# RWKV block: one argument for all exponentials of the recurrence, and Silu for the gate in every pair

## The edit

The gate is ScalarE's Silu in every pair, one VectorE product per gate falls away, and the factor 0.5 in the folded W2 becomes 1. The recurrence computes one argument z = before + w - k instead of two: exp(-relu(z)) and exp(-relu(-z)) serve the carries as before, and the output's ratio is divided through by the weight of the old sums, so that they enter unmultiplied and the fresh term is exp(CAP - relu(CAP - u - w - z)), with a cap at 40. VectorE's stage 1 has one operation in place of two and stage 5 one in place of two; ScalarE's Relus and exponentials of an item cover three tiles of 512 columns each instead of four. Two small constants are made in the opening.

```diff
--- before.py
+++ after.py
@@ -102,7 +102,8 @@
     return SPLIT_AT[("u", raw[1], 0) if raw[0] == "w1" else ("u", raw[1], 3) if raw[0] == "w3" else raw]
 
 
-WK = 12
+WK = 11
+CAP = 40.0
 SLOTS = 3
 HIDB = 4
 
...
@@ -189,9 +190,9 @@
         xt = sb("xt", [P, KT, 2 * N + 1])
         raw = [sb(f"raw{i}", [P, C])[:, :] for i in range(4)]
         hidb = [raw[i] for i in range(HIDB)]
-        z = sb("z", [P, 2, N])
-        e = sb("e", [P, 4, N])
-        e_one, e_two = e[:, 0:2, :], e[:, 2:4, :]
+        z = sb("z", [P, N])
+        e = sb("e", [P, 3, N])
+        near, kept, fresh = (e[:, i, :] for i in range(3))
         attf = sb("attf", [P, N])
         pab = sb("pab", [P, 3, N + 1])
         with ExitStack() as early:
...
@@ -1089,22 +1084,16 @@
                 bank = gamma[(j + 2) % 3] if piece == 5 else gamma[j % 3]
                 act.activation(to, bank[:, :], ACT.Copy).then_inc(u_copied, 1)
 
-            def gate_b_tanh(s, j):
+            def gate_b_silu(s, j):
                 wait(act, gate_b_sum, s, j + 1)
                 wait(act, fb_stored, s, 16 * j)
-                if is_first(s):
-                    act.activation(fb, u_two[j % 2], ACT.Silu).then_inc(tanh_b, 1)
-                else:
-                    act.activation(fb, u_two[j % 2], ACT.Tanh, scale=0.5).then_inc(tanh_b, 1)
-
-            def gate_a_tanh(s, j):
+                act.activation(fb, u_two[j % 2], ACT.Silu).then_inc(silu_b, 1)
+
+            def gate_a_silu(s, j):
                 wait(act, gate_a_sum, s, j + 1)
                 if j >= 2:
                     wait(act, ha_lo, s, DOWN_A.index(("w2", j - 2)) + 1)
-                if is_first(s):
-                    act.activation(fa[j % 2], p_one[j % 2], ACT.Silu).then_inc(tanh_a, 1)
-                else:
-                    act.activation(fa[j % 2], p_one[j % 2], ACT.Tanh, scale=0.5).then_inc(tanh_a, 1)
+                act.activation(fa[j % 2], p_one[j % 2], ACT.Silu).then_inc(silu_a, 1)
 
             def hidden_a_hi(s, i):
 
...
@@ -1133,14 +1122,16 @@
                 act.activation(hid[(i + ND) % SLOTS][:, 0, :], hidb[i % HIDB][:, :], ACT.Copy).then_inc(hb_hi, 1)
 
             def rectified(r, w):
-                wait(act, exp_arg, r, 2 * w + 2)
-                act.activation(e_one[:, :, :], z[:, :, :], ACT.Relu).then_inc(wkv_exp, 1)
-                act.activation(e_two[:, :, :], z[:, :, :], ACT.Relu, scale=-1.0).then_inc(wkv_exp, 1)
+                wait(act, exp_arg, r, w + 1)
+                act.activation(near, z[:, :], ACT.Relu).then_inc(wkv_exp, 1)
+                act.activation(kept, z[:, :], ACT.Relu, scale=-1.0).then_inc(wkv_exp, 1)
+                act.activation(fresh, z[:, :], ACT.Relu, bias=ceiling[:, w % KT:w % KT + 1]).then_inc(wkv_exp, 1)
 
             def exponentials(r, w):
-                for i, of in enumerate((e_one, e_two)):
-                    wait(act, wkv_exp, r, 4 * w + i + 1)
-                    act.activation(of[:, :, :], of[:, :, :], ACT.Exp, scale=-1.0).then_inc(wkv_exp, 1)
+                wait(act, wkv_exp, r, 5 * w + 2)
+                act.activation(e[:, 0:2, :], e[:, 0:2, :], ACT.Exp, scale=-1.0).then_inc(wkv_exp, 1)
+                wait(act, wkv_exp, r, 5 * w + 3)
+                act.activation(fresh, fresh, ACT.Exp, scale=-1.0, bias=cap[:, 0:1]).then_inc(wkv_exp, 1)
 
             def right_hi(r, k):
 
...
@@ -1300,7 +1291,7 @@
                     for j in range(FT):
                         act.wait_ge(w2_psum, j + 1)
                         act.activation(fly[1][:, j, :], acc[j % TT][:, :], ACT.Copy,
-                                       scale=0.5 / float(np.sqrt(H))).then_inc(w2_copied, 1)
+                                       scale=1.0 / float(np.sqrt(H))).then_inc(w2_copied, 1)
                         if j == 3:
                             rectified(0, 0)
                         if j == 8:
...
@@ -1479,42 +1470,39 @@
                                            carry[:, c, 0:1], ALU.add, ALU.max).then_inc(wkv_step, 1)
                 elif stage == 1:
                     wait(dve, wkv_step, r, at + 2)
-                    dve.scalar_tensor_tensor(z[:, 0, :], before, w, k, ALU.add, ALU.subtract).then_inc(exp_arg, 1)
-                    dve.scalar_tensor_tensor(z[:, 1, :], k, u, before, ALU.add, ALU.subtract).then_inc(exp_arg, 1)
+                    dve.scalar_tensor_tensor(z[:, :], before, w, k, ALU.add, ALU.subtract).then_inc(exp_arg, 1)
                 elif stage == 3:
-                    wait(dve, wkv_exp, r, 4 * w_item + 4)
+                    wait(dve, wkv_exp, r, 5 * w_item + 5)
                     ready(1)
-                    dve.tensor_tensor(z[:, 0, :], e_one[:, 0, :], v, ALU.mult).then_inc(wkv_step, 1)
-                    dve.tensor_tensor_scan(after[2], e_two[:, 0, :], e_one[:, 0, :],
+                    dve.tensor_tensor(z[:, :], near, v, ALU.mult).then_inc(wkv_step, 1)
+                    dve.tensor_tensor_scan(after[2], kept, near,
                                            carry[:, c, 2:3], ALU.mult, ALU.add).then_inc(wkv_step, 1)
                 elif stage == 4:
                     wait(dve, wkv_step, r, at + 4)
-                    dve.tensor_tensor_scan(after[1], e_two[:, 0, :], z[:, 0, :],
+                    dve.tensor_tensor_scan(after[1], kept, z[:, :],
                                            carry[:, c, 1:2], ALU.mult, ALU.add).then_inc(wkv_step, 1)
-                    dve.tensor_tensor(e_one[:, 0, :], e_two[:, 1, :], v, ALU.mult).then_inc(wkv_step, 1)
+                    dve.tensor_tensor(near, fresh, v, ALU.mult).then_inc(wkv_step, 1)
                 elif stage == 5:
                     wait(dve, wkv_step, r, at + 6)
-                    dve.tensor_tensor(z[:, :, :], wide(e_one[:, 1:2, :]), pab[:, 1:3, 0:N],
-                                      ALU.mult).then_inc(wkv_step, 1)
+                    dve.tensor_tensor(e[:, 0:3:2, :], e[:, 0:3:2, :], pab[:, 1:3, 0:N],
+                                      ALU.add).then_inc(wkv_step, 1)
+                elif stage == 6:
                     wait(dve, wkv_step, r, at + 7)
-                    dve.tensor_tensor(z[:, :, :], z[:, :, :], e[:, 0:4:3, :], ALU.add).then_inc(wkv_step, 1)
-                elif stage == 6:
-                    wait(dve, wkv_step, r, at + 8)
-                    dve.reciprocal(z[:, 1, :], z[:, 1, :]).then_inc(wkv_step, 1)
+                    dve.reciprocal(fresh, fresh).then_inc(wkv_step, 1)
                 elif stage == 7:
                     dve.tensor_tensor(carry_kept[:, :], pab[:, :, N], keep3[:, row3], ALU.mult).then_inc(wkv_step, 1)
+                    wait(dve, wkv_step, r, at + 8)
+                    dve.scalar_tensor_tensor(near, near, 0.5, fresh,
+                                             ALU.mult, ALU.mult).then_inc(wkv_step, 1)
                     wait(dve, wkv_step, r, at + 9)
-                    dve.scalar_tensor_tensor(z[:, 0, :], z[:, 0, :], 0.5, z[:, 1, :],
-                                             ALU.mult, ALU.mult).then_inc(wkv_step, 1)
+                    dve.tensor_tensor(carry[:, c, :], carry_kept[:, :], reset3[:, row3], ALU.add).then_inc(wkv_step, 1)
                     wait(dve, wkv_step, r, at + 10)
-                    dve.tensor_tensor(carry[:, c, :], carry_kept[:, :], reset3[:, row3], ALU.add).then_inc(wkv_step, 1)
-                    wait(dve, wkv_step, r, at + 11)
                     ready(2)
                     if w_item == 0:
                         wait(dve, att_stored, r - 1, 16 * KT)
                     elif w_item > KT:
                         wait(dve, att_stored, r, 16 * (c))
-                    dve.scalar_tensor_tensor(attf[:, :], th, 1.0, z[:, 0, :], ALU.add, ALU.mult).then_inc(att_full, 1)
+                    dve.scalar_tensor_tensor(attf[:, :], th, 1.0, near, ALU.add, ALU.mult).then_inc(att_full, 1)
 
             def hidden_a_lo(s, i):
 
...
@@ -1538,38 +1526,18 @@
             def hidden_a(s, j):
 
                 wait(dve, u_done, s, 7 * j + 7)
-                wait_gate(dve, gate_a, tanh_a, s, j + 1)
-                if is_first(s):
-                    dve.scalar_tensor_tensor(fa[j % 2], fa[j % 2], 2.0, gamma[j % 3][:, :], ALU.mult, ALU.mult)\
-                        .then_inc(ha_full, 1)
-                else:
-                    dve.tensor_tensor(fa[j % 2], fa[j % 2], gamma[j % 3][:, :], ALU.mult).then_inc(ha_full, 1)
+                wait(dve, silu_a, s, j + 1)
+                dve.tensor_tensor(fa[j % 2], fa[j % 2], gamma[j % 3][:, :], ALU.mult).then_inc(ha_full, 1)
 
             def gate_a_added(s, j):
                 wait(dve, u_copied, s, 4 * j + 1)
                 wait(dve, u_done, s, 7 * j + 2)
                 dve.tensor_tensor(p_one[j % 2], p_one[j % 2], alpha[:, :], ALU.add).then_inc(gate_a_sum, 1)
 
-            def gate_a_applied(s, j):
-                if is_first(s):
-                    return
-                wait(dve, tanh_a, s, j + 1)
```

(49 more changed lines are left out.)

## What the kernel has to compute

```python
def step(carry, kv_t):                     # the recurrence, over time, per channel
    aa, bb, pp = carry
    kt, vt = kv_t
    ww = u + kt
    p = jnp.maximum(pp, ww)
    e1 = jnp.exp(pp - p)
    e2 = jnp.exp(ww - p)
    y = (e1 * aa + e2 * vt) / (e1 * bb + e2)
    ww2 = w_eff + pp
    p2 = jnp.maximum(ww2, kt)
    e1b = jnp.exp(ww2 - p2)
    e2b = jnp.exp(kt - p2)
    return ((e1b * aa + e2b * vt, e1b * bb + e2b, p2), y)
...
return jnp.einsum('bth,ch->btc', jax.nn.sigmoid(r) * wkv, Wo)   # attention branch
...
up_gate = jnp.einsum('bsd,hd->bsh', x, W1)                      # feed-forward branch
up_lin = jnp.einsum('bsd,hd->bsh', x, W3)
hidden = jax.nn.silu(up_gate) * up_lin
hidden = fwht(hidden)
out = jnp.einsum('bsh,dh->bsd', hidden, W2)
```

## Where the time went without the edit

| quantity | value |
|---|---|
| time, median of three | 2700.82 us |
| span of the profiled execution | 2699.3 us |
| TensorE (PE) busy | 2659.5 us, 99% |
| VectorE (DVE) busy | 2175.4 us, 81% |
| ScalarE (ACT) busy | 1329.3 us, 49% |
| GpSimd (POOL) busy | 244.0 us, 9% |
| DMA, mean rate | 256 GB/s |
| TensorE clock granted, 600 to 2,400 us | 1.00 of 2.4 GHz |

### Profiler output for the unedited kernel

How to read it: one execution, slowest core, us unless ns; L and a number is a source line. 1 busy time by engine, 2 the same in 40 slices (tenths; PEclk the granted TensorE clock), 3 DMA queues, 4 the chain that set the end, 5 groups by cost and what they waited for, 6 DMA issues and landing times.

```text
span 2699.3 us, 34060 instructions
## 1 busy us (share of the span) xinstructions
PE 2659.5 (99%) x11616; PEld 2178.7 (81%) x11616; DVE 2175.4 (81%) x2938; ACT 1329.3 (49%) x2117; POOL 244.0 (9%) x180
## 2 busy tenths in 40 slices
PE   7999999999999999999999999999999999999999
PEld 5677778888888888888888888888888888888887
DVE  7878978888768888788887888868888788878784
ACT  6766564534544446444463445544455444544442
POOL 3488800000000000000000000000000000000000
PEclk9999999999999999999999999999999999999999
DMA  7798886877868778687787868778687787876777
GB/s 272 272 324 260 287 286 223 278 246 247 279 217 274 248 249 281 229 270 235 261 273 239 278 215 274 256 248 270 218 277 249 262 256 233 272 240 220 232 228 269
DMA packets 244953, 691.52 MB, mean 256 GB/s; under 512 B 31920, under 2 KB 31920, under 8 KB 244272
## 3 DMA queue, kind: packets, MB, share of 16 engines
q1 hardware_dynamic: 244784, 689.34, 76.8%
HBM read 575.94 MB, written 113.30 MB: 255 GB/s over the span
## 4 chain that ended last, share of the span: by engine, by line
PE 88%; DVE 5%; POOL 2%; ACT 2%; issue 1%; DMA 1%; SPq 0%; ACTq 0%; DVEq 0%
PE gamma L887 12%; PE gamma L890 12%; PE gamma L889 12%; PE acc L897 10%; PE acc L899 10%; PE acc L898 10%; PE gamma L969 4%; PE gamma L971 4%; PE gamma L970 4%; PE alpha L887 2%; PE alpha L889 2%; PE alpha L890 2%; PE alpha L969 1%; PE alpha L971 1%; PE alpha L970 1%
## 5 line engine op out<-in xcount | busy, mean ns | idle before, releaser
L1090 ACT ACTIVATE step<-gamma 128x512 f32<-128x512 f32 x512 | 305.6, 597 | 808.3 <-PE gamma L890 790.8
L887 PE MATMUL gamma<-xs_high,wring 128*128 128x512 f32 x1280 | 499.3, 390 | 12.0 <-POOL wring L767 7.7
L890 PE MATMUL gamma<-xs_low,wring 128*128 128x512 f32 x1280 | 498.3, 389 | 0.0
L889 PE MATMUL gamma<-xs_high,wring 128*128 128x512 f32 x1280 | 498.1, 389 | 0.0
L897 PE MATMUL acc<-vring,hid 128*128 128x512 f32 x1232 | 480.9, 390 | 4.7 <-DMA vring<-d_split 2.4
L899 PE MATMUL acc<-vring,hid 128*128 128x512 f32 x1232 | 479.6, 389 | 0.0
L898 PE MATMUL acc<-vring,hid 128*128 128x512 f32 x1232 | 479.5, 389 | 0.0
L887 PEld LDWEIGHTS gamma<-xs_high,wring 128*128 128x128 f32 x1280 | 240.2, 188 | 66.8 <-POOL wring L767 10.2
L890 PEld LDWEIGHTS gamma<-xs_low,wring 128*128 128x128 f32 x1280 | 240.2, 188 | 50.3
L889 PEld LDWEIGHTS gamma<-xs_high,wring 128*128 128x128 f32 x1280 | 240.3, 188 | 49.5
L897 PEld LDWEIGHTS acc<-vring,hid 128*128 128x128 f32 x1232 | 231.3, 188 | 57.4 <-issue 5.5
(11 more groups left out here) (179 smaller groups left out, 4753.5 us busy)
## 6 DMA issues: line engine op xcount, KB each, us to landing
wring<-u_split SPq DMA_DIRECT2D x336, 512.0 KB, 4.3
vring<-d_split SPq DMA_DIRECT2D x288, 512.0 KB, 4.3
wring<-r_split SPq DMA_DIRECT2D x168, 512.0 KB, 4.2
raw<-spilled SPq DMA_DIRECT2D x160, 256.0 KB, 4.2
spilled<-step SPq DMA_DIRECT2D x128, 256.0 KB, 4.4
wlast<-u_split SPq DMA_DIRECT2D x112, 256.0 KB, 3.4
u_split<-wring SPq DMA_DIRECT2D x48, 512.0 KB, 4.4
res<-x SPq DMA_DIRECT2D x16, 1024.0 KB, 8.1
```

The lines of the kernel that those rows point to most:

```text
L887: pe.matmul(bank[:, :], w[:, 0, col], high, start=fresh and kt == 0, stop=False, skip_group_check=True)
L889: pe.matmul(bank[:, :], w[:, 1, col], high, start=False, stop=False, skip_group_check=True)
L890: last = pe.matmul(bank[:, :], w[:, 0, col], low, start=False, stop=kt == 1, skip_group_check=True)
L1090: act.activation(to, bank[:, :], ACT.Copy).then_inc(u_copied, 1)
```

## Timing with the edit

The edit cost 0.62% of the run time.

The kernel after takes 2719.14 us (2718.36 to 2719.42), beside 2701.17 us for the kernel before: a ratio of 1.0062, 95% interval 1.0048 to 1.0075, slower by 18.0 us. The spans of the profiled executions, 2717.5 and 2699.3 us, differ by 18.2 us.

A forecast was written before the change was run, and what follows sets the result against it. TensorE was taken to bound the kernel; late copies would cost 2.6 us a pair, 18 us over seven, less 1 to 2 us regained early: 2,717 us, 2,705 to 2,728 at 8 in 10, slower by over 0.2% at 83%.

The forecast's parts named there:

- 98 more loads: ScalarE, the seven pairs after the first: about 14 table loads a pair, some 98 in all, 126 us on a half-idle engine.
- up step 1: Copy at 805.85 behind two loads, Silu and back to Exp: ends at 808.2, due about 806.9, a wait of 1.3 us.
- steps 3 and 11: Piece 7's copy comes behind exponentials and one load of 1.28 us: a wait of about 0.6 us, twice a pair.
- Step 13: Step 13 of each of the seven later pairs: a margin near nothing, 0.1 us.
- a pair's loss: TensorE's waits for late PSUM copies in each later pair: 2.6 us a pair, 18 us over seven.
- The gain ahead of the second pair: Opening and first pair, where VectorE and ScalarE hold TensorE up now and then: may give 1 to 2 us back.
- 0.7 us for a VectorE operation: VectorE: the change takes about 0.7 us per gate and one product of the recurrence.
- The rival that the prediction named: Copies' slack 0.6 us larger, only the double load shows, opening returns most: 2,700 us, not slower; within 0.2% given 13%.
- VectorE's time in the later pairs: From 600 to 1,200 us TensorE is busy 599.51 of 600 us, so whatever is taken from VectorE gives nothing back.

## Afterwards

### Why the prediction was right in its direction, and where two of its terms missed

**The main cause holds.** The change alternates Silu and Exp on ScalarE, and each switch is a table load of 1283 ns. In each of the seven pairs after the first, three PSUM copies come out late behind such loads, and TensorE waits for them. The number that shows it: with Tanh in Silu's place in those pairs and nothing else changed, the kernel took 2691.46 us in place of 2719.14 us, 27.7 us less, and its loads fell from 109 to 11. The forecast of some 98 more loads was exact.

**Which loads cost.** The prediction said that only those ahead of a due copy do, and named the steps: one long wait at up step 1, behind a load for Silu and one back for Exp, and one each at steps 3 and 11, behind one load. The trace has these three in each of the seven pairs and no other wait for a copy there. They account for four loads a pair; the other 70 of the 98, some 90 us in sum, have no wait of TensorE behind them. With the exponentials of steps 3 and 11 issued behind the copy, the number of loads stayed at 109, those two waits were gone, and the time fell to 2712.35 us. It fell no further because the exponentials then reached VectorE later, and TensorE waited 0.39 and 0.34 us for VectorE instead.

**Step 13.** The forecast gave it 0.1 us a pair; there is no wait.

**The size of a pair's loss was set too low.** The forecast was 1.3 + 0.6 + 0.6 + 0.1 = 2.6 us, 18 us over seven pairs. The trace lists waits of 1.73, 0.75 and 0.75 us, 3.2 us, and a pair is longer by more: 331.0 us in the two shortest pairs against 327.1 us, 3.9 us. Counted from the moment when the matmul was due, as the forecast did, the loss is 1.96 us at step 1 and 0.99 us at step 3. Three things make the difference:

- A switch takes 1.40 to 1.42 us of ScalarE, where 1.283 us was charged, because the instruction ahead of the load no longer overlaps its successor.
- The lighter Relus and exponentials save 0.58 us at step 1 where the forecast took 0.8 us, and 0.3 us at step 3 where it took 0.4 us. Five instructions replace four, and the two with a pointer for bias last 0.71 us, not 0.62 us. With the switches this puts the copy 0.5 us later than summed at step 1, and 0.2 us at step 3.
- The matmul starts 0.14 us after the end of the copy, and the next one 0.31 us after it instead of 0.23 us: 0.22 us per wait.

A wait that the trace lists is shorter than this loss by about 0.25 us. It begins only when the matmul before it has ended, which lasts 0.39 us where the next would have started after 0.23 us, and the slow first start of 0.31 us comes behind it. At 3.9 us a pair, seven pairs lose 27.3 us. Five pairs, from the second to the seventh, average 331.5 us, since three of them are 0.7 to 0.9 us longer than 331.0 us.

**The gain ahead of the second pair was set far too low.** The forecast said 1 to 2 us from the opening and the first pair, without a working. Measured: the first matmul that waits for the residual of the second pair starts at 678.73 us in the kernel after and at 686.45 us in the kernel before. That is 7.7 us earlier, with 3.9 us lost in that pair already, so 11.6 us were gained. TensorE's waits up to 460 us show where. For other engines it waited 29.1 us in the kernel before and 21.1 us in the kernel after, for DMA transfers 2.3 and 0.9 us, and some 1.6 us in the kernel before alone are a lower clock. Three waits of the kernel before that the kernel after does not have:

```profile
70.04 0.47 PE L969 MATMUL gamma<-mix,first_r 128*128 128x512 f32 x1 [1.67 <-ACT kvr L1083]
...
247.51 0.47 PE L887 MATMUL gamma<-xs_high,wring 128*128 128x512 f32 x1 [1.75 <-ACT step L1090]
...
325.81 0.50 PE L887 MATMUL gamma<-xs_high,wring 128*128 128x512 f32 x1 [1.08 <-POOL wring L767]
```

The lighter recurrence is what takes the 8 us of waits for other engines away. With the recurrence changed and the gate left alone TensorE waited 21.2 us for them, the kernel took 2692.47 us, 7.4 us less than the 2699.83 us of the kernel before timed beside it, and the later pairs took 327.1 us as before. That the DMA waits and the clock belong to the change is not shown.

In that stretch the recurrence is a chain over both engines: argument on VectorE, Relus and exponentials on ScalarE, scans on VectorE. TensorE waits on both and on GpSimd. Giving VectorE's two operations per item back to the kernel with Tanh in Silu's place cost 6.7 us (2698.11 against 2691.46 us); giving ScalarE two operations of 512 columns, 1.04 us an item where the change had saved 0.58 us, cost 9.6 us (2701.07 us). About 1.6 us of either is the clock. The forecast's 0.7 us for a VectorE operation is a duration of the later pairs, and in the opening and the first pair they are longer. The subtraction for the low half of a hidden tile, in the kernel before, over 140 to 300 us and over 600 to 1,200 us (min, median, max in ns):

```profile
L1524 DVE TENSOR_TENSOR hid<-step,hid x12: 723/1165/1775, 141.2 to 295.6; 128x512 fp32r<-128x512 f32 x12
```

```profile
L1524 DVE TENSOR_TENSOR hid<-step,hid x28: 626/684/693, 601.7 to 1188.2; 128x512 fp32r<-128x512 f32 x28
```

GpSimd is busy 146.68 of 165 us from 135 to 300 us, and 3.86 of 600 us from 600 to 1,200 us. The Trainium skill, page "SBUF — State Buffer", section "Who interferes with whom", says that a VectorE tensor_tensor with both inputs in SBUF contends with GpSimd's reads and that one of the two blocks; the trace agrees, with a median of 1165 ns against 684 ns. No run changed GpSimd's work, so it is not shown that this is why the operations are longer, nor how much of the gain comes by it.

**So the total was right by two misses that cancel.** The loss was forecast at 18 us and was about 30 us (seven times 3.9, and some 2.5 us in three pairs that are 0.7 to 0.9 us longer still, in two of which a DMA wait is listed). The gain was forecast at 1 to 2 us and was 11.6 us. 29.8 - 11.6 = 18.2 us is the difference of the spans. Putting Tanh in Silu's place gave back 27.7 us and not 29.8 us; the last pair of that run holds DMA waits of 3.2 us, that of the kernel after 1.35 us. The middle of the forecast, 2,717 us, is 2 us off, which is closer than the reasoning behind it earned: it is luck. The rival that the prediction named, more slack in the copies and most of the loss returned in the opening, was wrong in its first half, since all three copies are late, but its second half was nearer to the measured gain than the forecast's 1 to 2 us.

**VectorE's time in the later pairs is worth nothing,** as said. With tanh in place of Silu and no product on VectorE a pair takes 327.0 us, and with the product 327.1 us.

### What to carry to other kernels

Before a ScalarE function is exchanged, look at which of its neighbours in program order share a table with it, and at which due copy stands behind each switch: a load that runs in idle time cost nothing here, and one ahead of a PSUM copy was paid by TensorE as soon as the copy's slack was used up. Take 0.12 us more than the load itself for a switch, and 0.25 us more than the idle time that the trace lists for each wait, as measured here. Moving the switched work later helps only as far as the next engine that waits for it in order. And a chain that costs nothing where TensorE is gapless can cost much in the opening, so the two stretches want sums of their own, each with durations read in it; the recurrence's part alone, without the gate's, makes this kernel faster, 2692.47 us against 2699.83 us for the kernel before timed beside it.

### What was not expected of the hardware

**A pause of TensorE can cost twice.** In the run with Silu in every pair and the recurrence of the kernel before, TensorE paused 2.30 us, ran six matmuls at 0.23 us, and then about eight at 0.43 us, the 1.2 GHz level, before it was back at 2.4 GHz. The granted clock over the 10 us behind such a pause was 0.83 in five of seven pairs, with 37 matmuls in place of 44, so some 1.6 us came on top of it. Behind the pauses of 1.73 us in the kernel after it was 1.00 in all seven pairs. Behind the pause of 3.3 us at the end of the opening it is not the same in every run; the granted clock (the column after POOL) from 129 to 140 us in the kernel before, whose pause ends at 131.96 us, then in the kernel after, whose pause ends at 129.24 us:

```profile
129.00:140.00 11.00, 8.04 (x28) 6.49 (x29) 6.62 (x8) 4.20 (x8) 10.84 (x11) 0.84 0.90 329
```

```profile
129.00:140.00 11.00, 10.76 (x47) 8.94 (x48) 7.68 (x9) 6.53 (x14) 10.92 (x11) 1.00 0.87 312
```

In the kernel before eight matmuls start 0.43 us apart there, some 1.6 us lost; in the kernel after none does. The run with the new recurrence and the old gate had 0.72 there and lost some 2.6 us, and the run with Tanh in Silu's place had 1.00, so a comparison of a few microseconds between two such kernels has to take this out first.

**A switch of tables costs hardly more than its load.** In the timeline of the kernel after the load at 797.55 begins as the Relu ends at 797.53, and the exponential starts at 798.84, 1.31 us after it. From the start of that Relu to the start of the exponential are 2.02 us, against 0.62 us in the run with Tanh in Silu's place, which has no load there: 1.40 us for the switch. The Trainium skill, page "ScalarE: Activation LUTs", section "What ACT_TABLE_LOAD costs", has about 1283 ns for the load, which the trace confirms to the nanosecond, and about 1380 ns more for a drain. In this trace no such time stands between the instructions on either side, and the measurement decides. By an estimate from the page's 2.66 us per switch, with two switches ahead of the copy, the wait at step 1 would have been about 4.2 us, and 1.73 us were measured.
